# Fewer ring places for two input tiles in a fused cross-attention and quantised feed-forward kernel

### Which function is being tuned?

```python
# xattn: plain softmax attention of the normalised x over ctx, with a mask by key
scores = einsum('bsd,bmd->bsm', layernorm(x), ctx) / sqrt(512)
x = x + einsum('bsm,bmd->bsd', softmax(where(mask, scores, -1e30)), ctx)
# ffn, D = 512, FF = 2048
h = silu(bitlinear158(layernorm(x), w1, b1))      # rms_norm, 8-bit rounding, ternary weights
h = gelu(h, approximate=False)
h = layer_norm(h, ln_g, ln_b)
x = x + bitlinear158(h, w2, b2)
```

### What does the change do?

The ring of `xs` gets 12 places in place of 16, and that of `xT` 2 in place of 3. The rings of `ctx` (2) and `ctxT` (4) keep their sizes; their names are replaced by the numbers. The orders of all engines stay as they are.

```diff
-    XR = 16
-
-    CX = 2
-    CT = 4
-    XT = 3
+    XR = 12
     CR = 6
...
-        xT = sb("xT", [P, XT, DC, P])
+        xT = sb("xT", [P, 2, DC, P])
...
             def load_xT(t):
-                wait(sp, s_score, t - XT + 1)
-                sp.dma_start(xT[:, t % XT, :, :], xT_in[t, :, :, :]).then_inc(s_xT[t % XT], 16)
+                wait(sp, s_score, t - 1)
+                sp.dma_start(xT[:, t % 2, :, :], xT_in[t, :, :, :]).then_inc(s_xT[t % 2], 16)
 
             def load_ctxT(t):
-                wait(sp, s_score, t - CT + 1)
-                wait(sp, s_csp, (t - CT) // 2 + 1)
+                wait(sp, s_score, t - 3)
+                wait(sp, s_csp, t // 2 - 1)
...
             def scores(t):
...
-                pe.wait_ge(s_xT[t % XT], landed(t, XT))
+                pe.wait_ge(s_xT[t % 2], landed(t, 2))
                 for c in range(DC):
-                    mm = pe.matmul(score_ps, xT[:, t % XT, c, :], ctxT[:, t % CT, c, :], start=False, stop=(c == DC - 1))
+                    mm = pe.matmul(score_ps, xT[:, t % 2, c, :], ctxT[:, t % 4, c, :], start=False, stop=(c == DC - 1))
```

More of the change, by code:

```diff
@@ L89, in build @@
         xs = sb("xs", [P, XR, D])
-        ctx = sb("ctx", [P, CX, D])
-        ctxT = sb("ctxT", [P, CT, DC, P])
+        ctx = sb("ctx", [P, 2, D])
+        ctxT = sb("ctxT", [P, 4, DC, P])
         mask = sb("mask", [1, 2, G, P], U8)
@@ L141, in build @@
         s_out = [sem(f"out_stored{i}") for i in range(XR)]
-        s_ctx = [sem(f"ctx_landed{i}") for i in range(CX)]
-        s_ctxT = [sem(f"ctxT_landed{i}") for i in range(CT)]
-        s_xT = [sem(f"xT_landed{i}") for i in range(XT)]
+        s_ctx = [sem(f"ctx_landed{i}") for i in range(2)]
+        s_ctxT = [sem(f"ctxT_landed{i}") for i in range(4)]
+        s_xT = [sem(f"xT_landed{i}") for i in range(2)]
         s_mask = [sem(f"mask_landed{i}") for i in range(2)]
@@ L217, in load_xT @@
             def load_xT(t):
-                wait(sp, s_score, t - XT + 1)
-                sp.dma_start(xT[:, t % XT, :, :], xT_in[t, :, :, :]).then_inc(s_xT[t % XT], 16)
+                wait(sp, s_score, t - 1)
+                sp.dma_start(xT[:, t % 2, :, :], xT_in[t, :, :, :]).then_inc(s_xT[t % 2], 16)
             def load_ctxT(t):
-                wait(sp, s_score, t - CT + 1)
-                wait(sp, s_csp, (t - CT) // 2 + 1)
-                sp.dma_start(ctxT[:, t % CT, :, :], ctxT_in[t, :, :, :]).then_inc(s_ctxT[t % CT], 16)
+                wait(sp, s_score, t - 3)
+                wait(sp, s_csp, t // 2 - 1)
+                sp.dma_start(ctxT[:, t % 4, :, :], ctxT_in[t, :, :, :]).then_inc(s_ctxT[t % 4], 16)
             def load_ctx(t):
-                wait(sp, s_read, t - CX + 1)
-                sp.dma_start(ctx[:, t % CX, :], ctx_in[t, :, :]).then_inc(s_ctx[t % CX], 16)
+                wait(sp, s_read, t - 1)
+                sp.dma_start(ctx[:, t % 2, :], ctx_in[t, :, :]).then_inc(s_ctx[t % 2], 16)
             def load_mask(g):
@@ L558, in scores @@
                 pe.matmul(score_ps, ones_b[:, :], maskb[:, t // G % 2, t % G, :], start=True, stop=False)
-                pe.wait_ge(s_ctxT[t % CT], landed(t, CT))
-                pe.wait_ge(s_xT[t % XT], landed(t, XT))
+                pe.wait_ge(s_ctxT[t % 4], landed(t, 4))
+                pe.wait_ge(s_xT[t % 2], landed(t, 2))
                 for c in range(DC):
-                    mm = pe.matmul(score_ps, xT[:, t % XT, c, :], ctxT[:, t % CT, c, :], start=False, stop=(c == DC - 1))
+                    mm = pe.matmul(score_ps, xT[:, t % 2, c, :], ctxT[:, t % 4, c, :], start=False, stop=(c == DC - 1))
                 mm.then_inc(s_score, 1)
@@ L569, in column_sums @@
                 wait(pe, s_corr, t)
-                pe.wait_ge(s_ctxT[t % CT], landed(t, CT))
-                pe.wait_ge(s_ctxT[t % CT + 1], landed(t, CT))
+                pe.wait_ge(s_ctxT[t % 4], landed(t, 4))
+                pe.wait_ge(s_ctxT[t % 4 + 1], landed(t, 4))
                 for c in range(DC):
-                    mm = pe.matmul(csum_ps, neg[:, :], ctxT[:, t % CT:t % CT + 2, c, :], start=(c == 0), stop=(c == DC - 1))
+                    mm = pe.matmul(csum_ps, neg[:, :], ctxT[:, t % 4:t % 4 + 2, c, :], start=(c == 0), stop=(c == DC - 1))
                 mm.then_inc(s_csp, 1)
@@ L584, in readout @@
                 wait(pe, s_x1, t)
-                pe.wait_ge(s_ctx[t % CX], landed(t, CX))
+                pe.wait_ge(s_ctx[t % 2], landed(t, 2))
                 pe.wait_ge(s_turn, t + 1)
-                pe.matmul(read_ps, probT[:, t % 2, :], ctx[:, t % CX, :], start=True, stop=True).then_inc(s_read, 1)
+                pe.matmul(read_ps, probT[:, t % 2, :], ctx[:, t % 2, :], start=True, stop=True).then_inc(s_read, 1)
             def turn_factors(s):
```

### What does the profiler show before the change?

One profiled execution on the slowest core, in us unless ns is written; L12 is line 12 of the kernel. 1 busy time (PEld: TensorE's weight loads), 2 busy tenths in 40 slices (PEclk: granted clock), 3 DMA queues, 4 the chain that ended last, 5 costly groups with the idle time before them and its releaser, 6 DMA issues. The chain is left out here.

```text
span 433.0 us, 6914 instructions
## 1 busy us (share of the span) xinstructions
PE 380.0 (88%) x1849; PEld 204.2 (47%) x1878; DVE 378.4 (87%) x618; ACT 382.9 (88%) x519; POOL 274.3 (63%) x389
## 2 busy tenths in 40 slices
PE   1788988697999999989999899889989979789785
PEld 1565544344555554555455445545445434344232
DVE  4479568999899999999999898999998989999891
ACT  0449999999999999999999998999999999999930
POOL 4157557867385879664784569455568377647940
PEclk9899999899999999999999999999999998989999
DMA  7999992765838957668558485828736631262686
GB/s 253 406 345 316 322 298 52 151 167 99 194 73 237 179 156 147 182 149 225 117 169 230 123 205 138 233 67 209 204 107 153 99 72 36 39 135 55 161 173 148
DMA packets 110391, 73.88 MB, mean 171 GB/s; under 512 B 87049, under 2 KB 87057, under 8 KB 109585
## 3 DMA queue, kind: packets, MB, share of 16 engines
q1 hardware_dynamic: 110352, 73.43, 65.7%
HBM read 44.05 MB, written 8.39 MB: 121 GB/s over the span
## 5 line engine op out<-in xcount | busy, mean ns | idle before, releaser
L612 PE MATMUL z<-w1q,q1T 128*128 128x512 f16 x512 | 124.2, 386 | 6.2 <-DMA q1T<-q 3.8
L637 PE MATMUL acc<-w2q,q2T 128*128 128x512 f16 x512 | 117.3, 379 | 6.5 <-DMA q2T<-hid 6.1
L612 PEld LDWEIGHTS z<-w1q,q1T 128*128 128x128 f16 x512 | 49.1, 99 | 68.2 <-issue 13.1
L637 PEld LDWEIGHTS acc<-w2q,q2T 128*128 128x128 f16 x512 | 49.5, 98 | 63.4 <-DMA q2T<-hid 7.0
L1897 DVE SCALAR_TENSOR_TENSOR hid<-hid,nmu,gain 128x2048 f32<-128x2048 f32 x32 | 78.5, 2454 | 1.0 <-issue 1.0
L1906 DVE SCALAR_TENSOR_TENSOR hid<-hid,rstd,beta 128x2048 f32<-128x2048 f32 x32 | 75.7, 2366 | 1.8 <-POOL rstd L1517 1.6
L1911 DVE TENSOR_REDUCE am<-hid 128x1 f32<-128x2048 f32 x32 | 72.6, 2270 | 0.1
L1128 ACT ACTIVATE hid<-z,fac 128x1024 f32<-128x1024 f32 x64 | 70.7, 1113 | 1.8 <-PE z L617 1.4
L1150 ACT ACTIVATE junk_l<-hid 128x2048 bf16<-128x2048 f32 x32 | 60.9, 1904 | 7.2 <-DVE hid L1906 7.2
L1139 ACT ACTIVATE junk_v<-hid,gsum 128x2048 bf16<-128x2048 f32 x32 | 63.6, 1989 | 0.1
L1530 POOL TENSOR_SCALAR hid<-hid,kq 128x2048 f16<-128x2048 f32 x30 | 60.7, 2023 | 2.4 <-DVE kq L1920 2.2
(11 more groups left out here) (102 smaller groups left out, 564.8 us busy)
## 6 DMA issues: line engine op xcount, KB each, us to landing
ctxT<-in_ctxT_dram SPq DMA_DIRECT2D x32, 256.0 KB, 3.3
xs<-in_x_dram SPq DMA_DIRECT2D x32, 256.0 KB, 4.0
ctx<-in_ctx_dram SPq DMA_DIRECT2D x32, 256.0 KB, 3.4
xT<-in_xT_dram SPq DMA_DIRECT2D x32, 256.0 KB, 3.6
out_dram<-xs SPq DMA_DIRECT2D x32, 256.0 KB, 2.4
hid<-in_w1T_dram SPq DMA_DIRECT2D x4, 1024.0 KB, 9.2
hid<-in_w2T_dram SPq DMA_DIRECT2D x4, 1024.0 KB, 9.2
gain<-in_g_dram SPq DMA_DIRECT2D x1, 1024.0 KB, 7.0
```

The source lines that it names most:

```text
L612: pe.matmul(z_ps[h][:, c * CH:(c + 1) * CH], q1T[:, t % 4, k, :], w1q[:, k, f0:f0 + CH], start=(k == 0), stop=False)
L637: mm = pe.matmul(a, q2T[:, t % 2, c, :], w2q[:, c, :], start=False, stop=(c == FC - 1))
```

### How fast was the old version?

| | before |
|---|---|
| median of 3 runs | 438.85 us (434.98 to 440.79) |
| the profiled execution: time / span | 434.98 us / 433.0 us |
| mean granted clock of TensorE | 0.983 |
| busy PE / DVE / ACT / POOL | 380.0 / 378.4 / 382.9 / 274.3 us |
| share of the span | 88% / 87% / 88% / 63% |
| busy ACT from 100 to 200 us | 97.50 us |
| share of 16 DMA engines, queue of all transfers | 65.7% |

### What happened to the run time?

The edit cost 1.4% of the run time.

| | before | after |
|---|---|---|
| median (12 runs each) | 436.04 us (431.73 to 442.12) | 441.85 us (438.11 to 443.63) |
| ratio, 95% interval | | 1.0141 (1.0100 to 1.0182) |
| the profiled execution: time / span | 434.98 / 433.0 us | 438.11 / 436.0 us |
| busy PE / DVE / ACT / POOL | 380.0 / 378.4 / 382.9 / 274.3 us | 385.1 / 378.6 / 383.9 / 274.9 us |
| mean granted clock | 0.983 | 0.984 |

The kernel became slower by 1.4%, some 6 us. VectorE, ScalarE and GpSimd do the same work within 1 us, so the time is waiting, put in somewhere.

A forecast was written before the change was run, and what follows sets the result against it. The prediction took the compute engines as close to full (ScalarE 88%, VectorE 87%, TensorE 88% of the span), time moving only where late transfers starve TensorE, then ScalarE. 438.85 plus about 2 gave 441 us, range 436 to 448.

The forecast's parts named there:

- The sum: Whole kernel: 438.85 plus about 2 us for late transfers gives 441 us; within 2% had a chance of 0.82.
- The strongest way to slower: Held transposes without slack: ten holds of 2 us reach full ScalarE, about 455 us; slower by over 2% had chance 0.15.
- The ring of x: SyncE's queue, mid-kernel: load t waits for store t-12 to land; transposes behind mostly have slack, so 0 to 2 us.
- That a hold costs only where it makes an engine run dry: SyncE's queue: time moves only where a later transfer makes TensorE, then ScalarE, run dry; no size of its own.
- The ring of xT: SyncE's queue: tile 2's q1 transpose 0 to 1 us late; loads 3, 5 and 12 add 0 to 2 us.
- load 8 of xT: SyncE's queue: issued at 49.22 before, it must wait for the scores of tile 6, held 5.5 us.
- the transpose of q2 for tile 6: Behind loads 16 and 17 of x: slips from 160.49 to 164.6, lands at 169.2; its matmuls began at 169.44.
- The number of holds: Loads of x waiting for stores in SyncE's queue: eight to ten holds of 1 to 2.2 us.
- The store's landing: Store t-12, which load t of x waits for, lands 2.4 us after its issue.

### Why was the prediction right in its time and wrong in its step?

The time was forecast as 441 us, 436 to 448, within 2% of before, and 441.85 us was measured. That it agrees within 1 us is luck. The sum said 438.85 plus about 2 us; the kernel before is nearer 436.0 us over 12 runs, and the change costs about 6 us (ratio 1.0141, 1.0100 to 1.0182), so that a base 2.8 us too high and a cost some 4 us too low made up for each other. The strongest way to slower was also added up wrongly: ten holds of 2 us, one for one on 438.85, make 459 us, not the 455 that the prediction gave.

**The main cause.** The change costs time through the waits that it adds to the in-order transfer queue, not through its memory: with the old rings and only the new waits the kernel took 1.0101 of the time before (1.0035 to 1.0167). What is shown of it is the ring of x. The ring of x alone took 1.0063 (1.0023 to 1.0103), and 13 places in place of 12, with the ring of xT still at two, brought 1.0141 down to 1.0046 (1.0013 to 1.0079). It acts through the load itself: with 12 places a load of x may leave only when the store twelve tiles back has landed, and it left 2.6 to 3.0 us ahead of its first reader for the late ones, where it had 4.6 to 6.8 us. With the ring of x at 12 and the same loads pushed 2 to 4 us further back, while the transposes behind them were set free, VectorE's waits for x after the first tile grew from 3.3 to 9.9 us and the time went from 1.0063 to 1.0211. The clearest single place is tile 19: VectorE waited 1.08 us for its x, ScalarE then 1.02 us, and the changed kernel fell back by 1.1 us. That is 1.1 of the 4.2 us that its profile lost after 115 us; the other steps aren't tied to one load.

**That a hold costs only where it makes an engine run dry: right.** 33 us of new holds in the transfer queue cost 6 us of time.

**The ring of xT: the hold right, its cost open.** The prediction had load 8 of xT held 5.5 us and the transpose of q1 for tile 2 issued at 56.5, 0 to 1 us late for its matmul. The load was held 6.0 us (46.02 and 0.43 of the load ahead of it, to 52.44). The transpose was issued at 53.76, as all was some 2.4 us early in that execution, and no wait for it showed. With the ring of xT alone at two places the kernel took 1.0047 (1.0000 to 1.0094), and by the medians of all runs nothing was lost (437.48 us against 437.97 before). The 0 to 3 us that were allowed hold both.

**The ring of x: the step that failed.** The prediction allowed it 0 to 2 us; alone it cost 0.63%, 2.8 us, and its interval is 1.0 to 4.5 us. The prediction counted what stands behind a held load, the transpose of q2 for tile 6 above all, and found slack there: that one moved by 2.1 us (160.49 to 162.60), not by the 4 foreseen, and its matmuls began at 168.83 us without a wait. But it never asked when the held load itself is needed. The row was there to be read: row statistics of tile 19 at 187.56 us, its load at 182.35 us. With a hold of 2 to 3 us out of a margin of 5.2 us, on a transfer of 4.0 us median (3.5 after), no slack is left: the load left 2.6 us ahead and came 1.08 us late. The number of holds was put at eight to ten of 1 to 2.2 us; there were 13, 22.1 us in all, the longest 3.6.

**What was not priced: the clock.** The largest step in the changed kernel's profile, 2.4 us, goes with the clock. The second product of tile 19 waited 2.33 us for its transpose, 0.4 more than before, and then ran its 16 matmuls in 5.31 in place of 3.63 us, at a granted clock of 0.70 from 318 to 322 us where it was 1.00 before. With the ring of x alone at 12 the loads were as late, the wait was 2.05 us and the matmuls took 3.63 us, so that the late loads bring this step isn't shown. The Trainium skill, "TensorE: Matmul & The Clock Gate", Part 1, says that a gate passes half or all of the pulses depending on how busy the array has been; the rows agree, 332 ns for 227 ns a matmul on average over a stretch that was partly at each level.

**The store's landing.** It was taken as 2.4 us from a row, and held. The Trainium skill, "DMA: Bandwidth & Descriptors", Anatomy of one DMA, puts most of a fixed cost of about 2 us in the receipt from the target memory, told there for the queue of GpSimd; an estimate from its formula for 256 KB is 2.6 us, and these stores of SyncE's show 2.4.

**Left open.** Whether the ring of xT costs anything. Two kernels with two places for xT and no holds of x to speak of took 1.0047 and 1.0046, but by the medians of all runs they are at 437.48 and 438.49 us with the kernel before at 437.97. TensorE does not wait for xT (0.2 us with that ring alone), and the transpose held by load 8 isn't a cause: with that transpose free the readout near 60 us was slow all the same, 1.74 us for 1.08. Nor can the start be read from single profiles. From 43 to 98 us the kernel with that ring alone lost 2.1 us on the kernel before and the changed kernel 2.9 us, but the one with eleven loads of x moved back, whose order and waits are those of before up to 110 us, lost 2.5 us there too.

A second cause that wasn't tested is the port that VectorE and GpSimd share (last section). In all six experiments, and neither in the profile of before nor in that of after, one instruction of GpSimd near 193 to 202 us was stretched to 2.90 to 2.93 us; with the ring of xT alone, ScalarE waited 2.50 us for it, and the difference to the kernel before grew by 2.6 us there. It came with either ring, so it isn't the mark of one; whether the altered waits bring it or chance isn't known. What the late load adds can be told from it: the wait of ScalarE was 3.25 or 3.26 us in the three kernels where load 19 of x had to come late, and 2.44 to 2.55 us in the three where it hadn't. Also, the step of 1.0 us near 245 us in the changed kernel has a wait of 0.94 us for x in front of it, of a load that no store held, and was not tested by itself.

### What carries over to other kernels?

When a ring gets smaller, write down for each load two times: when it may leave (now behind a store or a reader), and when its first reader comes; the margin has to cover the transfer, and what stands behind the load in an in-order queue is the second question, not the only one. A ring is too small by one where the load waits for a store that was issued just ahead of it; one more place (13 for 12) took most of the cost away, and what 16 buy over 13 is less than these runs can tell. The Trainium skill, "DMA: Bandwidth & Descriptors", Rules for kernel authors, has it as issuing the DMA early and waiting on its semaphore late; here the runs agree, with 1.5% lost when eleven loads left 2 to 4 us later.

### What did the runs show of the hardware?

A difference of 0.15 us in when GpSimd and VectorE start went with 2 us more for one instruction. GpSimd's `xc<-xs,sum` takes 0.69 us as a rule. In the kernel before it ran just ahead of a long VectorE instruction with two operands in SBUF; GpSimd first, then VectorE:

```profile
193.90 0.69 POOL L1471 TENSOR_SCALAR xc<-xs,sum 128x512 f32<-128x512 f32 x1
```

```profile
194.14 2.59 DVE L1897 SCALAR_TENSOR_TENSOR hid<-hid,nmu,gain 128x2048 f32<-128x2048 f32 x1
```

With two places for xT, the same pair:

```profile
193.13 2.90 POOL L1471 TENSOR_SCALAR xc<-xs,sum 128x512 f32<-128x512 f32 x1
```

```profile
193.22 2.33 DVE L1897 SCALAR_TENSOR_TENSOR hid<-hid,nmu,gain 128x2048 f32<-128x2048 f32 x1
```

GpSimd's instruction ended only after VectorE's, and ScalarE waited for it:

```profile
196.06 0.63 ACT L1118 ACTIVATE junk_x<-xc 128x512 bf16<-128x512 f32 x1 [2.50 <-POOL xc L1471]
```

The Trainium skill, "SBUF — State Buffer", SBUF: two separate sides, calls it an exclusive lock on a port pair that the two engines share, held for a whole instruction; the rows agree, 2.90 us for 0.69 when VectorE has it, and 2.59 for 2.33 us when GpSimd has. The page gives the pair to the one that starts first; here the recorded start of GpSimd's stretched instruction is 0.09 us ahead of VectorE's, so the recorded starts don't tell who gets it. Such instructions of GpSimd (0.69 us as a rule) took over 2.5 us six times in the profile before, five times in that after, and six to ten times in those of the experiments. It may be one reason why executions of one kernel differ by 10 us (431.73 to 442.12), and why a change of half a per cent can't be read from a single profile.

Issuing a transpose by DMA held SyncE's queue for 1.2 us as a rule (q1) and mostly 1.7 to 4 us (q2), where a plain load mostly held it for 0.43 us. In a queue that issues everything, that puts a bound on how late a load may be listed.
